# Layer 1's convolution in the first convolution's idle bank, three spreads at once in 32-row tiles, and another order of VectorE's tile

### Which function is being tuned?

```python
w = softmax(glog(mean of gn(x)) + 1x1 conv(gn(x)))      # 4 weights for each pixel
w = the top 2 of 4, divided by their sum
y = gn(x)
out = y * w[0] + (conv3x3(y, k1) + kb1) * w[1] \
    + (conv3x3(y, k2, dilation 2) + kb2) * w[2] + avgpool3x3(y) * w[3]
x = x + out                                              # layer 0
x = x + conv3x3(gn(x), weight) + bias                    # layer 1
```

### Which lines change?

- `spread` does all three weights of a tile at once, at the tile's start: each weight has 32 rows of `sel` and `w_row`, so a matmul takes 32 rows and 128 columns, and the three go to three banks. Before, each weight took all 128 rows, with zeros in the rest, in four column tiles of 32.
- Layer 1 has no bank of its own: tile `j` goes to `p_v1[(j + 1) % 2]`, the one that the first convolution does not use in that tile. Its matmuls come before the pooling ones. The bank is free for it once `sum` of the tile before is done, and free again for the first convolution of the next tile once `residual` is done.
- In VectorE's tile `sum` of the tile before comes first, the router's stages come in one row, and `residual` moves from the front of the next tile to just before the pooling product of its own tile.

```diff
-        p_l1 = pb("p_l1", [P, QT, W])
-        p_w = [pb(f"p_w{j}", [P, QT, W]) for j in range(2)]
+        p_w = [None] + [pb(f"p_w{m}", [P, QT, W]) for m in range(1, N_OPS)]
...
+        def l1_bank(j):
+            return p_v1[(j + 1) % 2]
...
-                order = (("residual", "router", "router", "sum", "router", "router", "sum", "early", "product",
-                          "product", "router", "product", "router", "late", "x"),
-                         ("residual", "router", "router", "sum", "router", "router", "sum", "router", "product",
-                          "mid1", "router", "router", "product", "late1", "product", "x"))
+                order = (("sum", "first", "x", "sum", "early") + ("router",) * 6 +
+                         ("product", "product", "residual", "product", "late"),
+                         ("sum", "x", "sum") + ("router",) * 7 +
+                         ("product", "mid1", "product", "late1", "residual", "product"))
...
-                    streams = dict(sum=sum_stages(k - 1), residual=residual(k - LAG * TU - 1),
+                    streams = dict(sum=sum_stages(k - 1), residual=residual(k - LAG * TU),
...
-            def spread(n, u, t, ops):
-                k = n * NT + u * TU + t
-                need(pe, rw_ready, 3 * k + ops[-1] - 2)
-                for m in ops:
-                    for g in range(QT):
-                        for b in range(B4):
-                            last = mm(p_w[spread_bank(t, m)][b * C:b * C + C, g, :],
-                                      sel[m - 1][:, t * QT + g, b * C:b * C + C], w_row[:], start=True, stop=True)
-                    last.then_inc(pw_ready, 1)
+            def spread(n, u, t):
+                need(pe, rw_ready, 3 * (n * NT + u * TU + t))
+                for g in range(QT):
+                    for m in range(1, N_OPS):
+                        rows = slice(m * K_OP, (m + 1) * K_OP)
+                        last = mm(p_w[m][:, g, :], sel[rows, t * QT + g, :], w_row[rows, :], start=True, stop=True)
+                        if g == QT - 1:
+                            last.then_inc(pw_ready, 1)
...
-                        spread(n, u, t, (1, 2))
+                        spread(n, u, t)
...
                         need(pe, out0_ready, k - 1)
+                        need(pe, out_ready, k - LAG * TU)
                         vertical(p_v1[t], w_v1, 0, u, t).then_inc(v1_psum, 1)
...
-                        spread(n, u, t, (3,))
...
+                    if runs1:
+                        v = (u - LAG) % NU
+                        if t == 0:
+                            pe.wait_ge(seams_in[1][v % 2], seams_count(n + (u - LAG) // NU, v))
+                        need(pe, out_ready, k - LAG * TU - 1)
+                        if live or k <= G * TU:
+                            need(pe, out0_ready, k)
+                        vertical(l1_bank(t), w_l1, 1, v, t).then_inc(l1_psum, 1)
                     if runs0:
                         need(pe, pool_weighted, k)
                         pooled(u, t).then_inc(pool_psum, 1)
...
-                    if runs1:
-                        v = (u - LAG) % NU
-                        if t == 0:
-                            pe.wait_ge(seams_in[1][v % 2], seams_count(n + (u - LAG) // NU, v))
-                        need(pe, out_ready, k - LAG * TU)
-                        vertical(p_l1, w_l1, 1, v, t).then_inc(l1_psum, 1)
```

More of the change, by code:

```diff
@@ L100, in build @@
         w_pool = sb("w_pool", [P, 2, 2 * C], F16)
-        sel = [sb(f"sel{m}", [P, QU, P], F16) for m in range(1, N_OPS)]
+        sel = sb("sel", [P, QU, P], F16)
         idn = sb("idn", [P, P], F16)
@@ L200, in build @@
                   (stage_sw, [w_sw[:, p_, :] for p_ in (HI, LO)])]
-        N_TAPS = 3 * len(vertical_taps()) + B4 + N_OPS - 1
-        small = [(avg_sb[:], avg), (idn[:], ident),
+        N_TAPS = 3 * len(vertical_taps()) + B4
+        small = [(avg_sb[:], avg), (idn[:], ident), (sel[:].rearrange("p q m -> p (q m)"), select),
                  (w_pool[:, 0, :], vpool), (gb1_sb[:], gb1), (gw2_sb[:], gw2t), (gb2_sb[:], gb2), (sb_sb[:], sb_),
@@ L267, in close @@
                 assert self.k == self.per, (self.k, self.per)
-        def spread_bank(t, m):
-            return (3 * t + m - 1) % 2
+        def l1_bank(j):
+            return p_v1[(j + 1) % 2]
         X_END = 2 * NU - STAT_AHEAD
@@ L306, in _ @@
                 sp.dma_start(dst, src).then_inc(consts_in, 16)
[L308 to L311, removed]
+            sp.wait_ge(stage_zero, 1)
             for k, b, kh in vertical_taps():
@@ L407, in x_stats @@
                     src = xs[i % X_TILES][:]
+                if u == 0 and t == 0:
+                    need(dve, mean_in[0], n)
                 nc.vector.bn_stats(bst[0][:, u * TU + t, :], src.rearrange("p q w -> p (q w)")).then_inc(bst_step[0], 1)
             nc.vector.memset(flat[:, 0:starts[-1]], 0.0).then_inc(stage_zero, 1)
-            for m in range(1, N_OPS):
-                nc.vector.memset(sel[m - 1][:], 0.0).then_inc(stage_zero, 1)
             init = Order(dve, init_step, 0, 30)
@@ L606, in residual @@
                     dve.wait_ge(l1_psum, j + 1)
-                    nc.vector.scalar_tensor_tensor(dst, p_l1[:], 1.0 / (X_SCALE * W_SCALE), dst, ALU.mult,
+                    nc.vector.scalar_tensor_tensor(dst, l1_bank(j)[:], 1.0 / (X_SCALE * W_SCALE), dst, ALU.mult,
                                                    ALU.add).then_inc(out_ready, 1)
@@ L648, in ends @@
                     x_ends[n], x_gates[n] = finish_stats(0, n), gate(n)
-                    stages.update(early=x_ends[n], late=x_ends[n])
+                    stages.update(first=x_ends[n], late=x_ends[n])
                 if x_event(s, 1) is not None:
@@ L758, in op_weights @@
                 need(act, READERS[m], k)
-                nc.scalar.activation(rw[m][:], p_w[spread_bank(k % TU, m)][:], ACT.Copy,
+                nc.scalar.activation(rw[m][:], p_w[m][:], ACT.Copy,
                                      scale=UNSCALE[m]).then_inc(rw_ready, 1)
@@ L962, in step @@
                     if t == 0 and x_runs and u == X_END:
+                        logits_read(n, u)
                         group_mean(0, n + 1)
@@ L976, in step @@
                     if t == 0 and out0_end:
+                        if live or has(s + 2):
+                            logits_read(n, u)
                         group_mean(1, n - 1)
-                    if runs1:
-                        v = (u - LAG) % NU
-                        if t == 0:
-                            pe.wait_ge(seams_in[1][v % 2], seams_count(n + (u - LAG) // NU, v))
-                        need(pe, out_ready, k - LAG * TU)
-                        vertical(p_l1, w_l1, 1, v, t).then_inc(l1_psum, 1)
             group_mean(0, 0)
```

### What does the profiler show before the change?

How to read it: one execution, slowest core, us unless ns; L and a number is a source line. 1 busy time by engine, 2 the same in 40 slices (tenths; PEclk the granted TensorE clock), 3 DMA queues, 4 the chain that set the end, 5 groups by cost and what they waited for, 6 DMA issues and landing times.

```text
span 4599.1 us, 205869 instructions
## 1 busy us (share of the span) xinstructions
PE 4355.5 (95%) x86720; PEld 2449.8 (53%) x86720; DVE 4052.6 (88%) x8955; ACT 2889.8 (63%) x4719; POOL 2421.2 (53%) x2052
## 2 busy tenths in 40 slices
PE   4889999999999999999999999999999999999996
PEld 2545555555555545555555555555655555555552
DVE  7999989889898988998989898899998999888861
ACT  3566666666666666666666666666666666666654
POOL 2545555555555545555555555555555555555542
PEclk9999999999999999999999999999999999999999
DMA  6668889898898888888888898888888888887865
GB/s 191 160 152 231 240 223 241 222 240 240 228 236 229 232 216 227 239 233 227 227 235 235 219 239 211 236 230 229 239 220 237 231 236 237 232 211 198 213 164 172
DMA packets 350701, 1018.55 MB, mean 221 GB/s; under 512 B 74608, under 2 KB 93264, under 8 KB 349776
## 3 DMA queue, kind: packets, MB, share of 16 engines
q1 hardware_dynamic: 349776, 1005.30, 82.8%
HBM read 257.38 MB, written 134.22 MB: 85 GB/s over the span
## 4 chain that ended last, share of the span: by engine, by line
PE 71%; DVE 19%; issue 6%; SPq 1%; DMA 1%; ACT 1%; POOL 1%; DVEq 0%; ACTq 0%; POOLq 0%
PE p_l L898 17%; PE p_dil L908 17%; PE p_v L898 16%; PE p_pool L918 11%; PE p_w L889 6%; PE p_misc L870 2%; DVE beats L531 2%; DVE image L591 2%; DVE bst L408 2%; DVE p_v L618 2%; DVE image L607 1%; DVE rw L624 1%; DMA seams<-norm 1%; DVE rw L630 1%; DVE diff L552 1%
## 5 line engine op out<-in xcount | busy, mean ns | idle before, releaser
L801 POOL TENSOR_TENSOR norm<-scaled,norm 128x512 f16<-128x512 f32 x1024 | 1136.8, 1110 | 1823.8 <-ACT norm L722 1823.8
L759 ACT ACTIVATE rw<-p_w 128x512 f32<-128x512 f32 x1536 | 869.7, 595 | 1471.0 <-PE p_w L889 1426.3
L898 PE MATMUL p_l<-norm,w_l 128*32 128x512 f16 x9216 | 1101.1, 381 | 43.5 <-DVE image L607 22.0
L908 PE MATMUL p_dil<-dil_wins,w_v 128*32 128x512 f16 x18432 | 1117.5, 383 | 9.7 <-issue 9.7
L898 PE MATMUL p_l<-seams,w_l 128*32 128x512 f16 x9216 | 1104.0, 381 | 7.2 <-issue 7.2
L898 PE MATMUL p_v<-seams,w_v 128*32 128x512 f16 x9216 | 1102.8, 381 | 3.3 <-issue 3.3
L898 PE MATMUL p_v<-norm,w_v 128*32 128x512 f16 x9216 | 1100.0, 381 | 5.4 <-issue 5.3
L712 ACT ACTIVATE scaled<-image,coef 128x512 f32<-128x512 f32 x1024 | 829.4, 810 | 109.7 <-POOL norm L801 69.6
L722 ACT ACTIVATE norm<-image,coef 128x512 f16<-128x512 f32 x1024 | 824.8, 805 | 6.0 <-DMA seams<-norm 4.9
L808 POOL TENSOR_TENSOR base<-base,rw 128x512 f32<-128x512 f32 x512 | 662.3, 1294 | 252.8 <-DVE rw L624 252.5
L918 PE MATMUL p_pool<-seams,w_pool 128*32 128x512 f16 x6144 | 766.5, 381 | 1.1 <-issue 1.1
(11 more groups left out here) (90 smaller groups left out, 5655.2 us busy)
## 6 DMA issues: line engine op xcount, KB each, us to landing
seams<-norm SPq DMA_DIRECT2D x832, 325.0 KB, 5.5
dil_wins<-norm SPq DMA_DIRECT2D x1856, 130.0 KB, 3.5
image<-in_x SPq DMA_DIRECT2D x256, 512.0 KB, 5.8
out_y<-image SPq DMA_DIRECT2D x256, 512.0 KB, 3.9
xs<-in_x SPq DMA_DIRECT2D x468, 256.0 KB, 6.1
seams<-norm SPq DMA_DIRECT2D x192, 260.0 KB, 4.4
dil_wins<-norm SPq DMA_DIRECT2D x192, 97.5 KB, 2.9
seams<-norm SPq DMA_DIRECT2D x192, 65.0 KB, 4.1
```

The lines of the kernel that those rows point to most:

```text
L759: nc.scalar.activation(rw[m][:], p_w[spread_bank(k % TU, m)][:], ACT.Copy, scale=UNSCALE[m]).then_inc(rw_ready, 1)
L801: nc.gpsimd.tensor_tensor(dst[:, :, LO, :], scaled[layer][:], dst[:, :, HI, :], ALU.subtract).then_inc(lo_ready[layer], 1)
L898: last = mm(dst[b * C:b * C + C, :, :], weights[:, kw, wp, tap * C:tap * C + C], rows, start=m == 0, stop=m == len(todo) - 1)
L908: last = mm(p_dil[b * C:b * C + C, :, :], w_v2[:, kw, wp, C * (b // 2):C * (b // 2) + C], win[:, (EVEN, ODD)[b % 2], t * QT:t * QT + QT, x ...
```

### How fast was the old version?

| what | value |
|---|---|
| median of three runs | 4603.89 us (4597.0 to 4625.27) |
| the profiled execution | 4600.95 us, span 4599.1 us |
| TensorE busy | 4355.5 us, 95% |
| VectorE busy | 4052.6 us, 88% |
| ScalarE busy | 2889.8 us, 63% |
| GpSimd busy | 2421.2 us, 53% |
| granted TensorE clock, mean | 0.989 |
| chain that ended last | PE 71%, DVE 19%, issue 6% |

### What did the forecast say?

VectorE's loop was taken to bound the kernel: 7.9 - 1.2 + 1.6 + 0.6 = 8.9 us a tile against 8.70, 0.2 x 512 = about 100 us more. The forecast was 4680 us, range 4450 to 4800.

### Faster or slower?

New time over old: 1.0656, so slower.

The changed kernel takes 4908.16 us (4905.89 to 4909.14) against 4598.52 us before in the same comparison: 1.0656 times as long, interval 1.0633 to 1.0679. It is slower by about 310 us.

A forecast was written before the change was run, and what follows sets the result against it.

The forecast's parts named there:

- That VectorE and not TensorE would set the tile: VectorE's own loop, lengthened by the new order to 8.9 us a tile, would bound the kernel, with TensorE waiting.
- The 8.3 us a tile that the prediction gave TensorE alone: TensorE's tile of 8.70 us less 0.3 to 0.4 us for lighter spreads; about 4420 us if nothing else bound it.
- A wait of about 1.6 us a tile: VectorE idle between pooling product and sum, for GpSimd's additions and the hand-overs: about 1.6 us in every tile.
- 1.2 us of router operations stretched beside GpSimd gone: VectorE's router operations, slowed beside GpSimd's in the old order, would lose that stretching: 1.2 us a tile.
- 0.6 us of new stretching: One GpSimd subtraction still meets the router, now in one row, and lengthens VectorE's tile by about 0.6 us.
- The loop of 7.9 - 1.2 + 1.6 + 0.6 = 8.9 us a tile: VectorE's old busy time, less old stretching, plus wait and new stretching; against 8.70 us, about 100 us more in 512 tiles.
- The fast case: GpSimd's remaining work misses the router; VectorE's loop is 8.3 us, the time about 4420 us; faster by over 1%: 0.32.
- That the wait can be filled with router stages: In VectorE's old order the residual and two router stages filled the time now idle, about 1.6 us a tile.

### Why was the prediction right in direction and wrong in size?

The measured cause: in VectorE's new order the sum of a tile stands right behind the pooling product, and waits 1.57 us a tile on average, in 512 tiles, for GpSimd to add that product. With the new order alone (layer 1's matmuls ahead of the pooling ones, as it needs), and banks and spreads as before, the kernel took 4931.44 us (1.0717 times before) with the same wait of 1.57 us a tile. With GpSimd's last addition left out of the changed kernel, the wait fell to 0.09 us a tile and the time to 4510.20 us in a single run.

- **That VectorE and not TensorE would set the tile: right.** The chain that ended last went from 71% TensorE to 50% VectorE and 20% GpSimd. TensorE did wait for the residual, 0.77 us a tile, but not for the sum, and where banks were separate again that wait was gone and the kernel no faster. The lighter spreads are real (TensorE's busy time on them fell from 70.9 us over 69 tiles to 25.6 us over 65, in 600 us), but with the order fixed they and the shared bank together moved the time by 23 us. The 8.3 us a tile that the prediction gave TensorE alone were not reached in any run: without GpSimd's last addition a tile took 8.55 us.
- **A wait of about 1.6 us a tile: right**, 1.57 us. It is more than the 1.28 us of the addition, because GpSimd's other addition is not done when the pooling product is, and each hand-over takes about 0.1 us.
- **1.2 us of router operations stretched beside GpSimd gone, 0.6 us of new stretching: near in sum.** That put VectorE's busy time at 7.9 - 1.2 + 0.6 = 7.3 us a tile; it was 7.43 us. The two terms were not measured one by one.
- **The loop of 7.9 - 1.2 + 1.6 + 0.6 = 8.9 us a tile: the failed step.** It added the new wait to the busy time and set it against the whole old tile of 8.70 us, and put VectorE's other idle time at nothing without a reason. That was 0.29 us a tile: 0.17 us of gaps between router operations that need each other's results (0.09 us before, when other work stood between more of them), 0.09 us of waits for TensorE, the rest small. Measured, the sum is 7.43 + 1.57 + 0.29 = 9.29 us, 0.56 us above the 8.72 us of before instead of 0.2, or 288 us instead of about 100. The rest, some 20 us, lies outside the steady part.
- **The range, 4450 to 4800 us: too low at the top.** The estimate of 4680 us was set below its own sum, about 100 us above 4600. The fast case that the prediction named, GpSimd's work missing the router altogether, did not come about: router operations were still stretched, one in each tile of a unit to 457 and 605 ns on average, against 0.28 and 0.27 us undisturbed.
- **That the wait can be filled with router stages, as the old order did: not as cheaply as it looks.** With the sum put behind one statistics operation and two router stages the wait vanished, but VectorE's busy time rose from 7.43 to 8.64 us a tile and the kernel took 4719.20 us. With the statistics operation alone ahead of the sum it took 4744.28 us. What makes up the last 2.6% above the kernel before was not separated.
- **What the prediction did not see: the shared bank needs the new place of the residual.** With the bank and the spreads but VectorE's old order the kernel took 5356.19 us, 1.1622 times before: TensorE waited 1.49 us a tile for the bank, and behind one such wait, of 2.58 us, ran part of the first convolution at half its clock. The parts of the change do not add up: order alone +331 us, TensorE's parts alone +749 us, both +310 us.

### What carries over to other kernels?

Where two engines hand a tile to and fro, add up the loop that a new order closes: every operation on it, each hand-over, the other engine's whole queue in front of the operation, and the idle time that was there already. An engine that is busy half the time can be on the path almost one to one: with half of GpSimd's last addition left out, 0.55 us of its 1.28 us, the wait and the tile were 0.51 us shorter each. Before a wait is filled with other work, look whether that work can run beside the engine that is waited for; and before two accumulations share a bank, find the reader that frees it and where it stands in its engine's order.

### What was not expected of the hardware?

- With the shared bank and VectorE's old order, TensorE, after 2.58 us of idle, was granted half its clock (0.50, 1.2 GHz) for about 3 us; in the tile before, after 0.86 us of idle, it kept 1.00. From 2000 to 2600 us the first convolution's matmuls took 435 ns on average, against 379 ns in the kernel before, and the mean granted clock of the run was 0.935, against 0.989.
- Two GpSimd operations back to back do not shut VectorE's router out for good. With the sum behind two router stages, one router operation came through between them, each of the two ending 0.09 to 0.15 us after a GpSimd operation (GpSimd's spans are rough).
- In one tile of the changed kernel (2306.77 us) six spread matmuls in 32-row tiles took 0.40 us, and the next matmuls, in column tiles again, started 0.32 us after the first of the six; no gap shows there at the change of tiling.
